# A transformer layer on one core: the projection's reciprocal rows are loaded from ScalarE's queue instead of SyncE's

### What is the reference?

```python
ada = silu(t_emb) @ w_ada + b_ada
shift_a, scale_a, gate_a, shift_f, scale_f, gate_f = split(ada, 6)
x = x + gate_a * attn(modulate(ln(x), shift_a, scale_a))      # 16 heads of 36, softmax, w_proj
h = modulate(ln(x), shift_f, scale_f)
x = x + gate_f * (gelu(h @ w_fc1 + b_fc1) @ w_fc2 + b_fc2)
# then, with U, _ = qr(P) and R = expm of a skew matrix made from cond:
z = x @ U
x = x + (z @ R - z) @ U.T
```

### What was edited?

The 22 loads of reciprocal rows leave SyncE's `load_attention` and become `load_recips`, issued by ScalarE: those of blocks 0 and 1 at the start of its stream, those of block `it + 2` in iteration `it`, right after the first gated evacuation. Sources, destinations, sizes, number of DMAs and the semaphore they count on stay as they were.

```diff
             def load_attention(it):
...
                 for p0 in (0, tail):
                     sp.dma_start(oi[p0:p0 + tail, u, full, :], g["attnT"][r0 + full * P:r0 + D, cols]).then_inc(o_in[u], 16)
-                for c, p0, p1, h in HEAD_ROWS:
-                    of = g["recips"][it // BPB * H + h:it // BPB * H + h + 1, cols]
-                    sp.dma_start(rb[p0:p1, u, c, :], bass.AP(tensor=of.tensor, offset=of.offset, ap=[[0, p1 - p0], [1, BLK]])
-                                 ).then_inc(o_in[u], 16)
...
         def _(act):
             s.give(act, "p_ready", "xm_ready", "r_ready")
 
+            def load_recips(it):
+
+                u, cols = it % 2, slice(it % BPB * BLK, it % BPB * BLK + BLK)
+                for c, p0, p1, h in HEAD_ROWS:
+                    of = g["recips"][it // BPB * H + h:it // BPB * H + h + 1, cols]
+                    act.dma_start(rb[p0:p1, u, c, :], bass.AP(tensor=of.tensor, offset=of.offset, ap=[[0, p1 - p0], [1, BLK]])
+                                 ).then_inc(o_in[u], 16)
+
+            load_recips(0)
+            load_recips(1)
...
                     if m == SPLIT_AT and prev:
                         modulate(it - 1)
                     gated(it, m)
+                    if m == 0 and it + 2 < NBLK:
+                        load_recips(it + 2)
                 if nxt:
                     attention_hi(it + 1)
```

### Where does the old version spend its time?

How to read it: one execution, slowest core, us unless ns; L and a number is a source line. 1 busy time by engine, 2 the same in 40 slices (tenths; PEclk the granted TensorE clock), 3 DMA queues, 4 the chain that set the end, 5 groups by cost and what they waited for, 6 DMA issues and landing times. The chain is left out here.

```text
span 3919.3 us, 44990 instructions
## 1 busy us (share of the span) xinstructions
PE 3691.5 (94%) x16470; PEld 2389.9 (61%) x16470; DVE 2124.2 (54%) x4252; ACT 1423.3 (36%) x2612; POOL 94.8 (2%) x81
## 2 busy tenths in 40 slices
PE   5799989999999999999999999968869999999998
PEld 2688855555555555555555555427757877788775
DVE  4455557767767777777667777506722222222322
ACT  1122204555555555555555555534511111111111
POOL 0000000000000000000000000000000000000000
PEclk8899979999999999999999999989989999999998
DMA  5344441122212212122211212039763343433432
GB/s 172 102 146 145 145 128 48 27 71 56 65 46 54 71 50 71 27 71 57 64 48 52 71 50 71 9 88 310 259 232 105 109 134 121 134 125 105 138 98 79
DMA packets 261072, 387.35 MB, mean 99 GB/s; under 512 B 127027, under 2 KB 137267, under 8 KB 247190
## 3 DMA queue, kind: packets, MB, share of 16 engines
q1 hardware_dynamic: 260622, 384.88, 33.0%
q10 hardware_dynamic: 264, 0.05, 0.0%
HBM read 263.69 MB, written 119.85 MB: 98 GB/s over the span
## 5 line engine op out<-in xcount | busy, mean ns | idle before, releaser
L1121 DVE TENSOR_REDUCE max_parts<-shared 128x1 f32<-128x512 f32 x2048 | 1246.6, 680 | 542.7 <-PE shared L1002 542.5
L936 ACT ACTIVATE probs<-scoresT 128x512 f32<-128x512 f32 x2048 | 1062.8, 606 | 782.0 <-PE scoresT L982 769.4
L994 PE MATMUL av<-probs,v_stat 128*64 128x512 f32 x4096 | 940.4, 601 | 0.0
L982 PE MATMUL scoresT<-q_stack,k_stack 110*128 110x512 f32 x2048 | 842.2, 413 | 2.1 <-ACT probs L936 2.0
L1002 PE MATMUL shared<-k_stack,q_stack 108*128 108x512 f32 x2048 | 803.1, 419 | 21.2 <-DVE max_parts L1121 19.3
L994 PEld LDWEIGHTS av<-probs,v_stat 128*64 128x64 f32 x4096 | 272.3, 137 | 511.4 <-issue 409.6
L982 PEld LDWEIGHTS scoresT<-q_stack,k_stack 110*128 110x128 f32 x2048 | 388.7, 190 | 282.4 <-issue 206.1
L1002 PEld LDWEIGHTS shared<-k_stack,q_stack 108*128 108x128 f32 x2048 | 396.5, 194 | 182.2 <-DVE max_parts L1121 108.8
L1817 DVE CAST hid_hi<-hid 128x512 fp32r<-128x512 f32 x144 | 62.9, 437 | 720.7 <-ACT hid L1659 720.7
L1785 PE MATMUL acc<-hid_hi,w_ring 128*128 128x512 f32 x1296 | 418.1, 394 | 11.2 <-DMA w_ring<-w_lo_scratch 11.1
L1659 ACT ACTIVATE hid<-hid_ps,b_fc 128x512 f32<-128x512 f32 x144 | 99.2, 689 | 840.1 <-PE hid_ps L1717 840.1
(11 more groups left out here) (248 smaller groups left out, 2890.9 us busy)
## 6 DMA issues: line engine op xcount, KB each, us to landing
w_ring<-w_hi_scratch SPq DMA_DIRECT2D x144, 288.0 KB, 2.7
w_ring<-w_lo_scratch SPq DMA_DIRECT2D x144, 256.0 KB, 3.3
q_stack<-q_hi_scratch SPq DMA_DIRECT2D x64, 288.0 KB
k_stack<-k_hi_scratch SPq DMA_DIRECT2D x64, 288.0 KB
x_blk<-in_x SPq DMA_DIRECT2D x9, 1152.0 KB, 6.9
w_part<-in_L_cond_w_fc SPq DMA_DIRECT2D x32, 324.0 KB, 4.0
w_hi_scratch<-w_part_hi SPq DMA_DIRECT2D x32, 324.0 KB, 3.8
w_lo_scratch<-w_part_lo SPq DMA_DIRECT2D x32, 324.0 KB, 3.4
```

The lines of the kernel that those rows point to most:

```text
L936: act.activation(pr[i % RING][:, x * 512:(x + 1) * 512], sc[(2 * i + x) % SCORES][:, :], ACT.Exp, scale=SCALE).then_inc(exp_done, 1)
L982: pe.matmul(sc[i % SCORES][:, :], k[u][0:STK + 2, m * P:(m + 1) * P], q[u][0:STK + 2, x * 512:(x + 1) * 512], start=True, stop=True).then_ ...
L994: last = pe.matmul(av[x * VW:(x + 1) * VW, :], vst[n % 2][:, m, :], pr[i % RING][:, x * 512:(x + 1) * 512], start=(m == 0), stop=(m == KT ...
L1121: dve.tensor_reduce(mxp[:, qt, kc:kc + 1], bk[:, :], op=ALU.max, axis=AX.X).then_inc(use_free, 1)
```

### How fast was the old version?

| what | before |
|---|---|
| median of 3 runs | 3919.62 us |
| the profiled execution, its own time | 3921.07 us |
| its span in the profile | 3919.3 us |
| TensorE busy (share of the span) | 3691.5 us (94%) |
| VectorE busy | 2124.2 us (54%) |
| ScalarE busy | 1423.3 us (36%) |
| mean granted clock of TensorE | 0.967 |

### What happened to the run time?

Run time went up by 1.0%.

The changed kernel takes 3962.15 us (median of 4 runs, 3954.27 to 3966.78) against 3922.14 us of the kernel before (4 runs, 3911.93 to 3930.49): ratio 1.0104, 95% interval 1.0088 to 1.0121, that is 1% slower, some 40 us. The forecast was 3938 us, in 3919 to 3957. The profiled execution took 3959.17 us, with a span of 3957.4 us and a mean granted clock of 0.962.

The account below looks back on a forecast made before the run. Pace was set by the start (VectorE waiting for the bias) and a per-block loop through three engines, not by transfers once block 1 runs. Sum: -6 + 22 + 3 = +19 us on 3919.6; predicted 3938 us, 8 in 10 between 3919 and 3957.

Parts of the forecast that it names:

- The start: Projection start: without 22 loads in front, weights and bias are issued 8.8 us earlier; a gain of 6 us.
- Blocks 1 to 5: Projection blocks 1 to 5: ScalarE's 22 issues delay the modulation, passed on whole; 5 x 4.5 = 22 us.
- Block 0: Projection's block 0, without modulation: last projection group waits about 1 us, up to 9 if issues stretch; 3 taken.
- SyncE's relief behind the start: SyncE's queue, freed of the reciprocal loads: shortens nothing that TensorE waits for; no gain counted.
- The rival to the other side: Blocks: ScalarE issues in some 4 us or less, absorbed by its waits; about 3914 us; no separate chance given.

### Why was the prediction wrong?

The measured loss is 40 us (ratio 1.0104, 1.0088 to 1.0121) where 19 us were forecast. The main cause is one that the prediction named, with its mechanism right: 22 DMA issues stand in ScalarE's program order ahead of the modulation (ScalarE's last step for the block before), and each block waits for them; that makes 33.1 us. The second part, 7.8 us at the start of the projection, is where it took a gain for granted. With ScalarE issuing for blocks 2 to 7 alone, the kernel took 1.0099 times the time before (39 us more); with ScalarE loading only the first two blocks, 1.0021 times (8 us). With ScalarE issuing no DMA in the projection but doing 7.25 us of copies that nobody reads in that place of blocks 0 to 5, the kernel took 1.0044 times (17 us), and in the profiled execution, the slowest of four, the projection grew by 23.8 us. So ScalarE's time alone brings the loss in the blocks about; the 22 issues hold it longer, 9.4 to 10.96 us.

**The start, from SyncE's first issue of the projection to TensorE's first matmul, forecast -6 us, measured +7.8: the step that failed.** The prediction counted that weights and bias are issued 8.8 us earlier and took that for an earlier landing. They were issued earlier, and landed later: the load of the second bias took 19.1 us from issue to landing instead of 7.6, and the weights' low part 20.8 instead of 10.6. (That ScalarE's own 44 issues would be out before its first copy held: they took 18.52 us, until 2637.7.) The DMA engines are 0.8 to 1.0 busy in this stretch, and 0.7 to 1.0 in the kernel before, so the start is set by the bytes ahead of the bias and not by the issuing of them. The change put more bytes ahead: the rows of block 1, some 1.3 MB, which used to be issued behind the bias and x, went into ScalarE's queue at once. With ScalarE loading only the rows of block 0, the start was back at 27.9 us, the same as before the change, and the wait for the bias 22.23 us against 22.27: the loss is block 1's rows, and the 8.8 us of freed issue are worth nothing. By an estimate, 1.3 MB at the 243 GB/s of that stretch are 5.4 us of the 7.8; what makes the rest is open. The Trainium skill, "DMA: Bandwidth & Descriptors", section "Issuing engines are not separate DMA queues", says that DMAs of all issuing engines run on the same 16 DMA engines and interleave, and that a second issuer saves only issue time; the trace agrees, in the doubled landing times. The profile page of the kernel before would have given the warning: the slice that ends 25 us into the projection shows 3 tenths of DMA behind a slice with 0, about what full DMA engines in these 25 of 98 us give, and the next slice shows 9 tenths. In the trace they are 0.95 busy in these 25 us.

**Blocks 1 to 5, forecast 22 us (4.5 each), measured 31.2, and 1.9 more in the block behind them: a term mis-sized.** The route held exactly: from the modulation to the next block's square root the time is 19.18 us, before 19.17 (block 2), and the delay of the modulation goes through whole. The first period grew by 4.5 us, as forecast. The later ones grew by 6.4 to 6.9 us, for two reasons that the sum did not have. First, the 22 issues took up to 10.96 us instead of the 7.4 to 8.8 counted: against the 9.4 of the first such block the next four add some 3.7 us together, and 0.8 more because the first issue went out 0.2 us ahead of the evacuation only in the first one. Second, TensorE's gap before the residual's transposes grew from 1.6 to 5.6 us, the granted clock fell to 0.50 behind it, the 20 transposes took up to 4.53 us instead of 2.40, and the next block's first evacuation began 0.4 to 1.6 us later than before in the blocks with loads: 4.3 us in four blocks, and 1.9 us in the block after, which had no issues of its own. These are read from the trace; no run held the clock apart from the gap that lowers it.

**Block 0, forecast +3, measured +0.2.** ScalarE's 22 issues in it took 8.9 us, not the 17.5 that the same loads had cost SyncE, and without a modulation in that block the delay was absorbed, as the lower bound of that term (1 us) had it.

**SyncE's relief behind the start, forecast as worth nothing: right.** SyncE's waits only grew longer; no wait of TensorE in the blocks ended with a transfer.

**The rival to the other side** was that ScalarE absorbs the issues if they take 4 us or less. The threshold it speaks of is real: with ScalarE issuing only 11 of the 22 rows (4.5 us) the undisturbed periods stayed at 25.49 us. The absorbed time is 4.0 us, by two measurements in the first such block: 7.25 us of copies cost 3.2 us, and 8.5 us of issues beyond the evacuation cost 4.5.

What stays open: with only a part of the rows moved (block 0's alone, those of blocks 2 to 7 alone, or 11 of the 22 rows), VectorE waited in block 1 for transfers, 2.3 to 3.8 us for x and in one case 3.6 us for reciprocal rows, which it did with the whole change as little as before it. In the kernel before, VectorE came to x 13.6 us after its issue, and it had landed in 11.4 us; in these three kernels it took 15.1, 22.2 and 19.7 us. The 4.6 MB load of MLP weights had landed before x was issued, so it is not that load in flight; the order of the transfers was not tested. These waits and the low clock behind them are the 5.1 us more that the projection took with block 0's rows alone moved, and most of the loss with half the rows.

### What carries over to other kernels?

A DMA issue is work of the engine that issues it. Before it moves to a compute engine, look at what stands behind it in that engine's order, and count the issues against the idle time between there and the next thing that others wait for: 4.0 us were free here, 4.5 us of issues cost nothing in an undisturbed block, and 9 to 11 us cost 4.5 to 6.9 a block.

Where the DMA engines are near 100% busy, a second queue brings nothing earlier; what it holds competes with the first queue's loads, so data for later blocks must not be put there ahead of what the first block waits for.

A new gap in TensorE's stream costs more than itself if the clock falls behind it: add the slower instructions after it.

### What did the runs show of the hardware?

- With two queues loading, two 0.2 KB loads with one value a partition held SyncE's queue for 6.62 and 7.65 us in issuing (1.35 and 2.89 us in the kernel before) and landed 23.4 and 18.4 us after issue (8.6 and 7.8 before). The 2 KB loads issued right ahead of them held it for 0.55 and 1.30 us.
- 22 such row loads took ScalarE 8.88 to 10.96 us to issue in the kernel after, and SyncE 8.81 to 17.50 us in the kernel before. With issues in its stream ScalarE runs nothing else, but the first issue starts while the activation ahead of it is still running (2715.62 for 0.78 us, and 2715.63).
- TensorE's granted clock was 1.00 behind a gap of 1.6 us before the residual's transposes and 0.50 behind gaps of 3.9 and 5.6 us; the same 20 transposes took 2.40 and up to 4.53 us.
